# A decoder layer on eight cores: the values' bias row leaves TensorE, the softmax is divided before its transposes, and the first transfer and product come in two halves

## The chip, the cores and the metric

The kernel runs on the 8 cores of one Trainium2 chip, each core on its own two of the 16 batch rows; the cores exchange nothing. A time is the device time of the slowest core in microseconds (us). TensorE (PE) multiplies into PSUM; VectorE (DVE) and ScalarE (ACT) compute on SBUF and PSUM; GpSimd (POOL) on SBUF; SyncE (SP) issues most of the transfers. Each engine takes its own instructions in order, and engines wait for each other on semaphores.

## What is computed

x is (16, 56, 256); the context is (16, 1500, 256), with a mask per context position. Everything is float32.

```python
# self-attention: 16 query heads, 8 key and value heads of 16, rotary embedding, the 28 keys of highest routing kept per head
x = layernorm(x + attn(x))
#   attn: softmax(where(top_k(sigmoid(x @ Wr + br)), rope(x @ Wq + bq) . rope(x @ Wk + bk) / 4, -inf)) @ (x @ Wv + bv) @ Wo + bo
# cross-attention over 1500 positions, scores clipped to +-50, then its own layernorm with gain
x = layernorm(x + xattn(x, ctx, mask))
# feed-forward with ternary weights and 8-bit activations: rmsnorm, up, silu, down, gain
x = layernorm(x + ffn(x))
```

## The kernel before

Each core holds its two rows of the batch as 128 partitions (two slots of 64, 56 of each used). The program is one `build` with a block per engine; the order of the work on each engine is written out by hand, and what an engine waits for is a semaphore named after its producer.

**The front.** SP issues the loads in order: `first_sb` (the transposed x and the query and key weights, 512 KB in one transfer, L433), `consts_sb` (routing weights, constants, value weights), the first context chunk in two halves, the cross key weights, and then the further context chunks and weights. PE starts with `keep_warm` (L705), WARM_FIRST = 11 products of a constant tile that nobody reads, then `queries_keys` (L463, two float32 products of 384 columns, each of which shows as two instructions, and the bias product L466), `route` (L473) and `self_values` (L523, with the bias product of one row L525). DVE rotates queries and keys (L1054 to L1060), starts the routing (L1007, L1009), PE transposes the rotated rows (`turn_queries_keys`, L481 and L483), DVE spreads the keys into `kbd` (L1063), ACT copies `qT` (L865), and PE makes the self-attention's scores (L494) and adds the mask (L511).

**The pieces.** Beside this PE works through the cross-attention's keys and values. The context comes in 6 chunks of 500 positions (3 per batch row); each is split into a high and a low part (`chi` by ACT or POOL, `clo` by DVE in `split_low`, L983), and each chunk gives 6 pieces: two of keys (L619) and four of values (L624). A piece is three rounds of products (high x high, high x low, low x high), the third needing the chunk's low part. `parts(first, last, rounds)` and `pieces(first, last)` place them in PE's order; ACT copies each finished piece out of PSUM (`take_pieces`, L816 for keys, L819 for values). The first 17 pieces (BEFORE) stand among the self-attention's steps, the others in the cycles.

**The self-attention's middle.** DVE subtracts the maxima into `pe` (L1079), ACT exponentiates in place (L843), PE transposes the exponentials (`turn_exponentials`, L533), ACT copies them to `pT` (L878), PE multiplies with the values (`self_products`, L545). Meanwhile DVE sums (L1084), takes the reciprocals (L1086), widens them to a 128x256 tile `st_wide` (L1088); PE transposes that (`turn_reciprocals`, L554), ACT copies it (`recT`, L882), and DVE multiplies the products with it into `oT` (L1093). Then PE projects (`self_project`, L562), DVE and POOL normalise to `x1`, PE transposes it (`turn_rows`, L569), ACT copies `x1T` (L889), and PE makes the cross queries (`cross_queries`, L578), which DVE (L1038) and ACT (L895) spread into `qbd`.

**The cycles.** 12 cycles follow, each with two tiles of 125 context positions: PE makes the scores (L655), some pieces, and the weighted sums of the two tiles before (`weigh`, L681); ACT exponentiates (L854), DVE clips (L1169). In between DVE works off `down_magnitudes` (L990), `split_low` of chunks 4 and 5 and the ternary weights, in the cycles that tuples at the top of the file name. The out projection, the feed-forward and the last normalisation end the program.

## Time and profile before

| | us |
|---|---|
| median of 3 runs (98.59 to 98.75) | 98.65 |
| the profiled execution, slowest core's time | 98.74 |
| its span, first to last instruction, core 3 | 96.9 |
| spans of the eight cores | 95.9 to 96.9 |
| busy on core 3: PE, weight loads, DVE | 88.5, 69.1, 63.3 |
| busy on core 3: ACT, POOL | 54.9, 19.3 |

The profile is that of one execution. The chain of work that ended last is followed back from the last instruction: PE holds 77% of it, transfers 5%, DVE 3%, waits on nothing that the profile shows 9%. In the chain a line is a start, a duration and who worked; the timeline gives the same with the tile's name, shape and count, and in brackets how long the engine had stood idle and what released it. A duration in the timeline covers the whole flight of an instruction, and neighbours overlap; the chain counts from one end to the next.

### The profile page before, as it was taken

What the parts mean: (1) busy time and instruction counts of PE and PEld (TensorE: products, weight loads), DVE (VectorE), ACT (ScalarE), POOL (GpSimd) and SP (SyncE); (2) the same over time, 40 slices, a digit from 0 to 9 for tenths busy, and PEclk for the clock granted to TensorE, in tenths of its full rate; (3) what the DMA queues carried; (4) which work ended last, traced back from release to release, by engine and by line L of the source; (5) the groups of instructions that cost most, each with busy time, mean ns of one, the idle gap of its engine ahead of it and who ended that gap; (6) DMA issues with size and microseconds to landing.
All of it is one profiled execution on the core that took longest, in us unless ns stands there. A gap on an engine that the chain in (4) does not pass through costs nothing.

```text
span 96.9 us, 3680 instructions; the slowest of 8 cores (95.9 to 96.9 us)
## 1 busy us (share of the span) xinstructions
PE 88.5 (91%) x1614; PEld 69.1 (71%) x1614; DVE 63.3 (65%) x155; ACT 54.9 (57%) x97; POOL 19.3 (20%) x25
## 2 busy tenths in 40 slices
PE   5959999999999999999999999999999999988800
PEld 2324798898878987887788778789989954435700
DVE  5205885956160825659728799999697785877660
ACT  4103493795539978885765876875775620019200
POOL 7956690410046400000000000000000000350020
PEclk9999999999999999999999999999999999999998
DMA  2899999999982000000000000000000000000001
GB/s 28 246 251 325 285 351 265 323 336 320 313 241 115 0 0 7 0 10 0 7 0 7 0 7 7 0 7 0 7 0 7 7 0 0 0 0 7 0 0 47
DMA packets 2879, 8.54 MB, mean 88 GB/s; under 512 B 447, under 2 KB 1071, under 8 KB 2608
## 3 DMA queue, kind: packets, MB, share of 16 engines
q1 hardware_dynamic: 2792, 8.25, 27.9%
q8 instruction: 13, 0.21, 0.9%
q10 hardware_dynamic: 72, 0.06, 0.2%
q14 instruction: 2, 0.02, 0.1%
HBM read 8.20 MB, written 0.11 MB: 86 GB/s over the span
## 4 chain that ended last, share of the span: by engine, by line
PE 77%; issue 9%; DMA 5%; DVE 3%; POOL 2%; POOLq 1%; DVEq 0%
PE SC L619 15%; PE SC L624 15%; PE SC L655 13%; PE A L681 11%; DMA first_sb<-in_first 5%; PE A L624 5%; PE A L619 3%; POOL small L972 2%; PE SC L463 2%; PE A L699 1%; PE A L523 1%; PE A L693 1%; PE SC L533 1%; PE SC L554 1%; PE SC L578 1%
## 5 line engine op out<-in xcount | busy, mean ns | idle before, releaser
L854 ACT ACTIVATE P<-SC,mbias,mscale 125x896 f32<-125x896 f32 (+1 forms) x25 | 25.3, 1066 | 11.0 <-PE SC L655 11.0
L1169 DVE TENSOR_SCALAR P<-P 125x896 f32<-125x896 f32 (+1 forms) x25 | 15.1, 607 | 9.6 <-ACT P L854 9.3
L655 PE MATMUL SC<-qbd,kst 32*125 32x112 f32 x384 | 13.7, 279 | 0.0
L972 POOL TENSOR_TENSOR small<-small,neg_half 128x1 f32<-128x1 f32 x4 | 2.2, 553 | 57.2 <-DVE small L1233 49.6
L655 PEld LDWEIGHTS SC<-qbd,kst 32*125 32x125 f32 x384 | 11.5, 183 | 1.3 <-ACT P L854 0.4
L681 PEld LDWEIGHTS A<-P,v 125*32 125x32 f32 x768 | 10.1, 110 | 2.6 <-issue 1.8
L681 PE MATMUL A<-P,v 125*32 125x56 f32 x768 | 11.7, 214 | 0.0
L705 PE MATMUL SC<-warm_w 128*128 128x512 bf16 x37 | 9.9, 425 | 1.1 <-DVE warm_w L1041 1.1
L705 PEld LDWEIGHTS SC<-warm_w 128*128 128x128 bf16 x37 | 3.9, 107 | 6.1 <-issue 1.9
L624 PE MATMUL SC<-wv_hi,chi 128*125 128x256 f32 x36 | 7.7, 303 | 0.0
L983 DVE TENSOR_TENSOR clo<-craw,chi 128x1000 fp32r<-128x1000 f32 x5 | 6.2, 1240 | 1.5 <-ACT chi L830 1.5
L816 ACT ACTIVATE kst<-SC,consts_sb 128x500 f32<-128x500 f32 x10 | 6.6, 675 | 0.8 <-PE SC L619 0.7
L624 PE MATMUL SC<-wv_lo,chi 128*125 128x256 f32 x36 | 6.9, 283 | 0.0
L624 PE MATMUL SC<-wv_hi,clo 128*125 128x256 f32 x36 | 6.8, 280 | 0.0
L619 PE MATMUL SC<-chi,wk_hi 128*128 128x500 f32 x20 | 6.8, 427 | 0.0
L619 PE MATMUL SC<-clo,wk_hi 128*128 128x500 f32 x20 | 6.1, 395 | 0.0
L619 PE MATMUL SC<-chi,wk_lo 128*128 128x500 f32 x20 | 6.0, 390 | 0.0
L624 PEld LDWEIGHTS SC<-wv_hi,chi 128*125 128x125 f32 x36 | 5.3, 186 | 0.8
L819 ACT COPY v<-SC 125x256 f32<-125x256 f32 x16 | 5.2, 377 | 0.4 <-PE SC L624 0.3
L624 PEld LDWEIGHTS SC<-wv_hi,clo 128*125 128x125 f32 x36 | 5.3, 186 | 0.0
L624 PEld LDWEIGHTS SC<-wv_lo,chi 128*125 128x125 f32 x36 | 5.3, 186 | 0.0
L931 POOL MEMSET v<- 128x3072 f32 x2 | 5.3, 2657 | 0.0
(197 smaller groups left out, 145.0 us busy)
## 6 DMA issues: line engine op xcount, KB each, us to landing
craw<-in_ctx_in SPq DMA_DIRECT2D x5, 500.0 KB, 9.5
up_raw<-in_w_up SPq DMA_DIRECT2D x1, 1024.0 KB, 14.5
down_raw<-in_w_down SPq DMA_DIRECT2D x1, 1024.0 KB, 16.4
rl<-in_rows_late SPq DMA_DIRECT2D x1, 640.0 KB, 10.1
first_sb<-in_first SPq DMA_DIRECT2D x1, 512.0 KB, 5.3
wo<-in_w_o SPq DMA_DIRECT2D x2, 256.0 KB, 10.1
half<-in_values SPq DMA_DIRECT2D x1, 506.0 KB, 6.9
wk_raw<-in_w_k SPq DMA_DIRECT2D x1, 256.0 KB, 7.6
```

The costliest lines, as they stand in the source:

```text
L619: mm = te.matmul(bank[:, 0:CH].rearrange("p (h n) -> p h n", h=2), wk[wi][:, k, 128 * r:128 * r + 128], c[:, n % CS, :, k, :], start=first ...
L624: mm = te.matmul(bank[0:CT, 0:D], c[:, n % CS, half, k, at_half:at_half + CT], wv[wi][:, k, :], start=first, stop=last)
L655: mm = te.matmul(S[rg][0:CT, n:n + PAIR], kst[b][rows_g, r, CT * (i + h):CT * (i + h) + CT], qbd[rows_g, b, r, :, :], start=h == r == 0, s ...
L681: mm = te.matmul(A[b][32 * g:32 * g + 32, SEQ * (2 * k + e):SEQ * (2 * k + e) + SEQ], v2[b][0:CT, i, p, 2 * e:2 * e + 2, :], P[t % PR][:, ...
L705: te.matmul(bank[:, 0:512], warm_w[:, :], spread(warm_w[:, :], 1, 4), start=True, stop=True)
L816: se.activation(kst[b][:, r, CH * c:CH * c + CH], bank[:, 0:CH], ACT.Identity, bias=kc[:, C_BK2 + r:C_BK2 + r + 1]).then_inc(k_ready, 1)
L819: se.copy(v2[b][0:CT, TPC * c + r - 2, :, 0:4:3, :], bank[0:CT, 0:D].rearrange("p (g e d) -> p g e d", e=2, d=HD)).then_inc(v_ready, 1)
L854: se.activation(o[:, :, q0:q1], S4[0:CT, :, n + q0:n + q1], ACT.Exp, bias=mbias[:, t:t + 1], scale=mscale[:, t:t + 1]).then_inc(p2_exp, 1)
L931: ge.memset(v2[b][:, :, :, 1:3, :], 1.0).then_inc(set_den, 1)
L972: ge.tensor_tensor(o, of, power[:, :], ALU.pow).then_inc(pow_done, 1)
L983: ve.tensor_tensor(clo[:, n % CS, :, :, :], raw(n), chi[:, n % CS, :, :, :].bitcast(F32), ALU.subtract).then_inc(clo_ready, 1)
L1169: ve.tensor_scalar(part, part, EXP_MAX, EXP_MIN, ALU.min, ALU.max).then_inc(p2_clip, 1)
```

## The change

- The values' bias is no longer a product of one row (L525). It is added after the attention: DVE adds it, per partition, when it copies the products out of PSUM into `oT`, in two halves. The bias lies in two new columns of `consts`.
- The exponentials in `pe` are divided by their sums before PE transposes them: DVE multiplies `pe` (128x896) in place by the reciprocals. `turn_reciprocals`, its widened tile and ACT's copy go.
- PE's order in the middle: pieces 6 to 9 now lie before the transposes of the exponentials, piece 10 between these and the products, piece 11 before the projection, 12 and 13 before the transposes of `x1`, only 14 after them. ACT's order follows. DVE's low part of chunk 2 comes after `oT`.
- The first transfer is two transfers of 256 KB, one for each half of the contraction, each with its semaphore; the first product's two halves wait for one each. 7 warming products stand ahead of the first half and 2 between the halves, where 11 stood ahead.
- The cross queries are made for the 112 columns in use, not 128.
- Chunk 4's low part moves from cycle 2 to cycle 1 on DVE, one step of the magnitudes from cycle 1 to cycle 2.

```diff
--- before.py
+++ after.py
@@ -55,9 +55,9 @@
 LATE = (2, 1, 2, 1, 2, 1, 1, 1, 2, 2, 2, 2)
-DOWN_MAGNITUDES = (0, 1, 1, 2)
+DOWN_MAGNITUDES = (0, 1, 2, 2)
 FIRST_LATE = 3
-LOWS = {4: 2, 5: 4}
+LOWS = {4: 1, 5: 4}
 SUMS_AT = 3
 TERNARY_AT = (5, 5, 6, 6, 7, 9, 9, 10)
 FINISH_AT = (7, 8)
@@ -65,7 +65,7 @@
 GAIN_AT = 8
-WARM_FIRST, WARM_OUT, WARM_NORM = 11, 3, 23
+WARM_FIRST, WARM_SECOND, WARM_OUT, WARM_NORM = 7, 2, 3, 23
 SCALE = float(HD) ** -0.5
 CLIP = 50.0
 EXP_MAX = float(np.exp(np.float64(CLIP)))
@@ -75,18 +75,18 @@
 QB = 127.0
-R_BV1, R_BO1 = 384, 512
+R_BO1 = 384
 R_BO2, R_LNG, R_LNB, R_NW, R_FG, R_LATE = 0, 256, 512, 768, 1024, 1280
 K_ID, K_DH, K_COS, K_SIN = 0, 128, 144, 160
 C_BQ2, C_BK2, C_BV2, C_BR, C_RS = 176, 178, 180, 182, 183
-C_HALF, C_BQ2H = 184, 186
-K_ALL = 188
+C_HALF, C_BQ2H, C_BV1 = 184, 186, 188
+K_ALL = 190
 L_K, L_V = KD * 32, KD * 32 + K_ALL
 L_ALL = L_V + KD * 128
-F_QK, F_ALL = KD * 128, KD * 512
+F_X, F_ROW = 128, 512
 H_ALL = KD * D + KD * HC
@@ -168,7 +168,7 @@
             def early(name, shape, dt=F32):
                 return lent.enter_context(nc.sbuf_tensor(name, shape, dt))
-            first_sb = early("first_sb", [128, F_ALL])
+            first_sb = early("first_sb", [128, KD, F_ROW])
             half0 = early("half0", [128, H_ALL])
             half1 = early("half1", [128, KD, HC])
             wk_raw = early("wk_raw", [128, KD * D])
@@ -197,15 +197,13 @@
             st_max = early("st_max", [128, NH])
             st_sum = early("st_sum", [128, NH])
             st_rec = early("st_rec", [128, NH])
-            st_wide = early("st_wide", [128, D])
-            recT = early("recT", [128, D])
             stats1 = early("stats1", [128, 6])
             mv1 = early("mv1", [128, 2])
             table = early("table", [128, 1])
             eps1 = early("eps1", [128, 1])
             rstd1 = early("rstd1", [128, 1])
-        xTt = first_sb[:, 0:F_QK].rearrange("p (k n) -> p k n", k=KD)
-        w1 = first_sb[:, F_QK:F_ALL].rearrange("p (k n) -> p k n", k=KD)
+        xTt = first_sb[:, :, 0:F_X]
+        w1 = first_sb[:, :, F_X:F_ROW]
         wv_raw = half0[:, 0:KD * D]
         c0_raw = [half0[:, KD * D:H_ALL].rearrange("p (k n) -> p k n", k=KD), half1[:, :, :]]
         pe4 = pe[:, :].rearrange("p (g j k) -> p g j k", g=NKV, j=2)[:, :, :, 0:SEQ]
@@ -237,7 +235,7 @@
         turned = [A[0], A[1], W[0], S[0]]
-        first_in = sem("first_in")
+        first_in = [sem(f"first_in{k}") for k in range(KD)]
         consts_in = sem("consts_in")
         brow_in = sem("brow_in")
         wk_in = sem("wk_in")
@@ -296,12 +294,10 @@
         p1_exp = sem("p1_exp")
         p1_sum = sem("p1_sum")
         p1_rec = sem("p1_rec")
-        p1_wide = sem("p1_wide")
+        p1_normed = sem("p1_normed")
         pT_ready = sem("pT_ready")
         pTa_copied = sem("pTa_copied")
         pTb_copied = sem("pTb_copied")
-        recT_ready = sem("recT_ready")
-        recT_copied = sem("recT_copied")
         oT_ready = sem("oT_ready")
         oT_copied = sem("oT_copied")
         o1_ready = sem("o1_ready")
@@ -430,7 +426,8 @@
                     sp.wait_ge(clo_ready, n - CR)
                 sp.dma_start(raw(n), ctx_in[n - 1, :, :, :, :]).then_inc(c_in[(n - 1) % CR], 16)
-            sp.dma_start(first_sb[:, :], first).then_inc(first_in, 16)
+            for k in range(KD):
+                sp.dma_start(first_sb[:, k, :], first[:, F_ROW * k:F_ROW * k + F_ROW]).then_inc(first_in[k], 16)
             sp.dma_start(consts_sb[:, :], consts).then_inc(consts_in, 16)
             sp.dma_start(half0[:, :], values_0).then_inc(half_in[0], 16)
             sp.dma_start(half1[:, :, :], ctx_0b).then_inc(half_in[1], 16)
@@ -458,9 +455,11 @@
         def _(te):
             def queries_keys():
-                te.wait_ge(first_in, 16)
                 for k in range(KD):
+                    te.wait_ge(first_in[k], 16)
                     te.matmul(S[2][:, 0:384], xTt[:, k, :], w1[:, k, :], start=k == 0, stop=False)
+                    if k == 0:
+                        keep_warm(S[0], WARM_SECOND)
                 te.wait_ge(set_ones, 1)
                 te.wait_ge(brow_in, 16)
                 te.matmul(S[2][:, 0:384], ones[0:1, :], brow[0:1, 0:384], start=False, stop=True).then_inc(qk_ready, 1)
@@ -516,19 +515,17 @@
             def self_values():
                 for b in range(B):
-                    for k in range(KD + 1):
+                    for k in range(KD):
                         for j in range(2):
-                            o = A[1][SLOT * j:SLOT * j + SLOT, 128 * b:128 * b + 128]
-                            if k < KD:
-                                te.matmul(o, xTt[:, k, SLOT * b:SLOT * b + SLOT], wv1[:, k, :], start=k == 0, stop=False)
-                            else:
-                                mm = te.matmul(o, ones[0:1, 0:SLOT], brow[0:1, R_BV1:R_BO1], start=False, stop=True)
+                            mm = te.matmul(A[1][SLOT * j:SLOT * j + SLOT, 128 * b:128 * b + 128],
+                                           xTt[:, k, SLOT * b:SLOT * b + SLOT], wv1[:, k, :],
+                                           start=k == 0, stop=k == KD - 1)
                 mm.then_inc(v1_ready, 1)
             def turn_exponentials():
                 te.wait_ge(s1_sub, 2)
-                te.wait_ge(p1_exp, 2)
+                te.wait_ge(p1_normed, 1)
                 for g in range(NKV):
                     mm = te.transpose(S[g // 4][:, 128 * (g % 4):128 * (g % 4) + 128],
                                       pe[:, 128 * g:128 * g + 128], ident)
@@ -546,18 +543,10 @@
                                        pT[:, g, SLOT * b:SLOT * b + SLOT], start=True, stop=True)
                 mm.then_inc(oT_ready, 1)
-            def turn_reciprocals():
-
-
-                te.wait_ge(p1_wide, 1)
-                for h in range(2):
-                    mm = te.matmul(S[2][:, 128 * h:128 * h + 128], st_wide[:, 128 * h:128 * h + 128], ident, start=True, stop=True)
-                mm.then_inc(recT_ready, 1)
-
             def self_project():
                 te.wait_ge(wo_in, 16)
-                te.wait_ge(oT_copied, 1)
+                te.wait_ge(oT_copied, KD)
                 for k in range(KD):
                     mm = te.matmul(S[1][:, 0:D], oT[:, k, :], wo[:, k, :], start=k == 0, stop=k == KD - 1)
                 mm.then_inc(o1_ready, 1)
@@ -575,8 +564,9 @@
                 te.wait_ge(x1T_copied, 1)
                 for j in range(KD):
                     for k in range(KD):
-                        mm = te.matmul(S[3 - 3 * j][:, 0:128], wq2[:, k, 128 * j:128 * j + 128],
-                                       x1T[:, k, :], start=k == 0, stop=k == KD - 1)
+                        mm = te.matmul(S[3 - 3 * j][:, 0:PAIR], wq2[:, k, 128 * j:128 * j + 128],
+                                       x1T[:, k, :].rearrange("p (b q) -> p b q", b=B)[:, :, 0:SEQ],
+                                       start=k == 0, stop=k == KD - 1)
                     mm.then_inc(q2_ready, 1)
             products = ((0, 0), (1, 0), (0, 1))
@@ -721,18 +711,16 @@
             parts(3, 4, range(3))
             masks()
             parts(4, 6, range(3))
-            parts(6, 8, (0,))
+            parts(6, 8, range(3))
+            parts(8, 10, range(3))
             turn_exponentials()
-            parts(6, 8, (1, 2))
-            parts(8, 10, (0,))
+            pieces(10, 11)
             self_products()
-            turn_reciprocals()
-            parts(8, 10, (1, 2))
-            pieces(10, 11)
+            pieces(11, 12)
             self_project()
-            pieces(11, 13)
+            pieces(12, 14)
             turn_rows()
-            pieces(13, 15)
+            pieces(14, 15)
             cross_queries()
             pieces(15, BEFORE)
             for c in range(CYCLES):
@@ -872,24 +860,21 @@
             take_pieces(0, 4)
             self_exponentials(0)
             self_exponentials(1)
-            take_pieces(4, 6)
+            take_pieces(4, 10)
             for h, copied in enumerate((pTa_copied, pTb_copied)):
                 se.wait_ge(pT_ready, h + 1)
                 se.copy(pT[:, 4 * h:4 * h + 4, :].rearrange("p g n -> p (g n)"), S[h]).then_inc(copied, 1)
-            take_pieces(6, 8)
             split_high(2)
-            se.wait_ge(recT_ready, 1)
-            se.copy(recT[:, :], S[2][:, 0:D]).then_inc(recT_copied, 1)
-            take_pieces(8, 10)
-            take_pieces(10, 11)
+            take_pieces(10, 12)
             magnitudes(0)
-            take_pieces(11, 13)
+            take_pieces(12, 13)
             magnitudes(1)
+            take_pieces(13, 14)
             se.wait_ge(x1T_ready, 1)
             se.copy(x1T[:, :, :].rearrange("p j n -> p (j n)"), S[2][:, 0:256]).then_inc(x1T_copied, 1)
-            take_pieces(13, 15)
+            take_pieces(14, 15)
             magnitudes(2)
-            src = S[0][:, 0:128].rearrange("p (b q) -> p b q", b=B)[:, :, 0:SEQ]
+            src = S[0][:, 0:PAIR].rearrange("p (b q) -> p b q", b=B)
             se.wait_ge(q2_ready, 2)
             for e in range(2):
                 se.activation(qbd[:, :, 1, e, :], src, ACT.Identity, bias=kc[:, C_BQ2H + e:C_BQ2H + e + 1],
@@ -1032,7 +1017,7 @@
             def queries():
-                src = S[3][:, 0:128].rearrange("p (b q) -> p b q", b=B)[:, :, 0:SEQ]
+                src = S[3][:, 0:PAIR].rearrange("p (b q) -> p b q", b=B)
                 ve.wait_ge(q2_ready, 1)
                 for e in range(2):
                     ve.tensor_scalar(qbd[:, :, 0, e, :], src, kc[:, C_BQ2:C_BQ2 + 1], kc[:, C_HALF + e:C_HALF + e + 1],
@@ -1085,12 +1070,13 @@
             ve.wait_ge(p1_sum, 1)
             ve.reciprocal(st_rec[:, :], st_sum[:, :]).then_inc(p1_rec, 1)
             ve.wait_ge(p1_rec, 1)
-            ve.tensor_copy(st_wide[:, :].rearrange("p (h d) -> p h d", d=HD), spread(st_rec[:, :], 2, HD)).then_inc(p1_wide, 1)
+            ve.tensor_tensor(pe3, pe3, spread(st_rec[:, :], 2, SEQ), ALU.mult).then_inc(p1_normed, 1)
+
+            ve.wait_ge(oT_ready, 1)
+            for k in range(KD):
+                ve.tensor_scalar(oT[:, k, :], S[0][:, 128 * k:128 * k + 128], kc[:, C_BV1 + k:C_BV1 + k + 1], None, ALU.add)\
+                  .then_inc(oT_copied, 1)
             split_low(2)
-
-            ve.wait_ge(oT_ready, 1)
-            ve.wait_ge(recT_copied, 1)
-            ve.tensor_tensor(rcos[:, 0:D], S[0][:, 0:D], recT[:, :], ALU.mult).then_inc(oT_copied, 1)
             ve.wait_ge(o1_ready, 1)
             ve.wait_ge(xb_ready, 1)
@@ -1328,10 +1314,12 @@
     for b in range(B):
         consts[32 * b:32 * b + NH, C_BR] = a["L0_attn_br"]
     consts[:, C_RS] = a["L0_xattn_residual_scale"]
+    groups = np.arange(NKV).reshape(2, 4).repeat(32, 1)
+    consts[:, C_BV1:C_BV1 + 2] = a["L0_attn_bv"].reshape(NKV, HD)[groups, p[:, 0] % HD].T
     consts[:, C_HALF:C_HALF + 2] = p // HD % 2 == np.arange(2)
     consts[:, C_BQ2H:C_BQ2H + 2] = np.where(p // HD % 2 == np.arange(2), a["L0_xattn_bq"].reshape(2, 128).T[:, 1:2], 0)
-    wq_k = by_partition(np.concatenate([a["L0_attn_Wq"][:, order], a["L0_attn_Wk"]], 1)).reshape(128, -1)
+    wq_k = by_partition(np.concatenate([a["L0_attn_Wq"][:, order], a["L0_attn_Wk"]], 1))
     shared = {
         "consts": np.concatenate([flat(w_r), consts, flat(a["L0_attn_Wv"])], 1),
         "w_k": flat(a["L0_xattn_Wk"].T),
@@ -1340,7 +1328,7 @@
         "w_o2": by_partition(a["L0_xattn_Wo"].T),
         "w_up": flat(a["L0_ffn_weight_up"].T),
         "w_down": flat(a["L0_ffn_weight_down"].T),
-        "rows_early": np.concatenate([a["L0_attn_bq"][order], a["L0_attn_bk"], a["L0_attn_bv"], a["L0_attn_bo"]]),
+        "rows_early": np.concatenate([a["L0_attn_bq"][order], a["L0_attn_bk"], a["L0_attn_bo"]]),
         "rows_late": np.concatenate([a["L0_xattn_bo"], a["L0_xattn_ln_gamma"], a["L0_xattn_ln_beta"],
                                      a["L0_ffn_norm_weight"], a["L0_ffn_gamma"]]),
     }
@@ -1356,9 +1344,9 @@
              "w_down", "rows_early", "rows_late")
     feeds = []
     for core in range(CORES):
-        first = [by_partition(padded[core].T).reshape(128, -1), wq_k]
+        first = np.concatenate([by_partition(padded[core].T), wq_k], 2)
         values_0 = [flat(a["L0_xattn_Wv"].T), context[core, 0, :, 0].reshape(128, -1)]
-        own = {"x": padded[core], "first": np.concatenate(first, 1), "values_0": np.concatenate(values_0, 1),
+        own = {"x": padded[core], "first": first.reshape(128, -1), "values_0": np.concatenate(values_0, 1),
                "ctx_0b": context[core, 0, :, 1], "ctx_in": context[core, 1:], "mask": mask[core]}
         own = {k: np.ascontiguousarray(v) for k, v in own.items()}
         feeds.append({f"in_{k}": (own | shared)[k] for k in names})
```

## Rows read from the trace of the kernel before

**Rows 1.** The cores: span and mean granted TensorE clock.

```profile
core 2: 96.9 us, clock 0.994
core 3: 96.9 us, clock 0.996
core 4: 95.9 us, clock 0.990
```

**Rows 2.** Chain that ended last, core 4: start us, us, what.

```profile
5.61 1.29 PE SC L463 x4
...
32.41 1.07 PE SC L655 x32
```

**Rows 3.** Chain that ended last, core 2.

```profile
1.06 4.88 PE SC L705 x11
5.93 1.90 PE SC L463 x4
...
22.20 0.64 PE SC L554 x4
...
33.41 1.07 PE SC L655 x32
```

**Rows 4.** Chain that ended last, core 3, the slowest.

```profile
0.74 5.25 DMA first_sb<-in_first
...
9.38 0.36 PE A L525 x4
...
10.69 0.37 PE SC L481 x2
...
15.55 2.94 PE SC L619 x12
...
21.92 0.53 PE SC L554 x3
...
22.94 0.94 PE SC L624 x8
...
28.85 0.24 PE SC L569 x2
...
31.18 0.89 PE SC L578 x8
```

**Rows 5.** Timeline, core 3, front: start, us, instruction, [idle before <- releaser].

```profile
1.06 3.96 PE L705 MATMUL SC<-warm_w 128*128 128x512 bf16 x11 [1.06 <-DVE warm_w L1041]
...
6.04 1.56 PE L463 MATMUL SC<-first_sb 128*128 128x384 f32 x4 [1.02 <-DMA first_sb<-in_first]
...
7.30 0.15 DVE L1048 TENSOR_SCALAR nbr<-consts_sb 128x1 f32<-128x1 f32 x1 [4.37 <-DMA consts_sb<-in_consts]
```

**Rows 6.** Timeline, core 3: rotation, routing, keys, first self-attention scores.

```profile
9.59 0.56 DVE L1060 TENSOR_TENSOR qkr<-qkr,rcos 128x384 f32<-128x384 f32 x1
...
10.32 0.50 DVE L1009 RECIPROCAL sg<-A 64x56 f32<-64x56 f32 x1
...
11.21 0.39 DVE L1063 TENSOR_TENSOR kbd<-SC,consts_sb 128x224 f32<-128x224 f32 x1 [0.39 <-PE SC L483]
...
11.74 0.64 PE L494 MATMUL SC<-kbd,qT 32*64 32x112 f32 x32
```

**Rows 7.** Timeline, core 3: DVE after the exponentials.

```profile
19.09 1.08 DVE L1084 TENSOR_REDUCE st_sum<-pe 128x16 f32<-128x896 f32 x1
...
20.49 0.30 DVE L1088 COPY st_wide<-st_rec 128x256 f32<-128x256 f32 x1
```

**Rows 8.** Timeline, core 3: chunk 4's low part and PE's load behind it.

```profile
44.88 1.19 DVE L983 TENSOR_TENSOR clo<-craw,chi 128x1000 fp32r<-128x1000 f32 x1
...
46.12 0.30 PEld L619 LDWEIGHTS SC<-clo,wk_hi 128*128 128x128 f32 x2 [0.28 <-DVE clo L983]
```

**Rows 9.** Timeline, core 3: ACT's copy of a key piece and of x1T.

```profile
28.89 0.68 ACT L816 ACTIVATE kst<-SC,consts_sb 128x500 f32<-128x500 f32 x1 [0.69 <-PE SC L619]
...
30.08 0.36 ACT L889 COPY qkr<-SC 128x256 f32<-128x256 f32 x1
```

## The prediction, made before the change was run

> **What bounds the kernel now.** I read the cores first, then the chain of work that ended last on three of them, then the timelines of VectorE (DVE), ScalarE (ACT) and TensorE (PE) at the places that the edits touch. The cores end within 1.0 us of each other; the slowest two, 2 and 3, decide the time [rows 1]. From the first product on, the chain is one unbroken run of PE instructions; no transfer stands in it after 6 us. A lead won early is kept: core 4 ends its first product at 5.61 + 1.29 = 6.90, core 2 at 5.93 + 1.90 = 7.83, the first cross scores L655 start at 32.41 against 33.41, and the spans are 95.9 and 96.9 [rows 1 to 3]. So each microsecond taken from PE's queue ahead of the cross attention should arrive at the end, unless a wait takes its place.
>
> The front has two bounds. On core 3 PE waits for the first transfer, which lands at 0.74 + 5.25 = 5.99 [rows 4]. On core 2 no such wait is in the chain: the eleven warming products, queued ahead of it, hold PE until 5.93, 0.443 us each, and then the first product takes 1.90 us where core 4 needs 1.29 for the same four instructions [rows 2, 3]. That is PE at the lower of its two clock levels (1.2 GHz) for part of it. If x is that part, x/2 + (1.90 - x) = 1.29, so x = 1.22 and the clock rose near 7.15.
>
> **Front: first transfer and product in halves, 7 + 2 warming products for 11.** Core 2 after: seven warming products end at 1.06 + 7 x 0.443 = 4.16. The first half of the product is two instructions at low clock, 1.29 us (all four take 1.29 at full clock), to 5.45 if its data is there; two warming products to 6.34; the second half runs 0.81 at low clock to 7.15, which does 0.405 of its 0.645, and ends at 7.39. That is **-0.44** against 7.83. On core 3 half of the product, two of the four instructions that take 1.56 from 6.04 [rows 5], then lies ahead of the second landing: -0.64 or a little less, the two warming products being in the way. The landing of the first half is not in the trace; it lies between half of the 5.25, 0.74 + 2.6 = 3.4, and the whole's 5.99. I take about 4, since core 2 shows no wait for the whole at 5.93. The second half should land where the whole did: the same bytes in the same queue, and the transfer behind it (consts), issued apart, is waited for only until 7.30, 1.3 us later [rows 5], so a further transfer in the queue does not pay its 5.25 again. SP issues one transfer more; all behind it wait for the queue's bytes anyway, so I cost that at nothing. If that cover is gone, each load moves by one issue, and the context's first halves, wanted by PE from about 11 us, become late.
>
> **Values without the bias row.** Four products L525 go, two chain pieces of 0.36, 0.72 in all [rows 4]. Behind them PE transposes the rotated queries and keys (L481 at 10.69), which DVE finishes at 9.59 + 0.56 = 10.15 [rows 4, 6]. PE without the bias rows would be there at 9.97, so it waits to about 10.22: 0.47 is left. Then the next wait comes closer: kbd (L1063) must follow the reciprocal L1009, which ends at 10.82, so it can run from 10.85 to 11.24 instead of 11.21 to 11.60, and the scores L494 that need it start 0.14 after it, at 11.38 instead of 11.74 [rows 6]. So **-0.37**; bounds 0.20 and 0.72. Queued behind PE's wait are the first four context products, which have slack before the scores.
>
> **Division ahead of the transposes.** Removed from PE: L554, 0.64 on core 2; on core 3 it spans 21.92 to 22.94, 1.02, with an issue gap inside [rows 3, 4]. Removed off the path: ACT's copy of the turned reciprocals. DVE loses a copy of 0.30 at 20.49 and gains a multiplication of 128x896. Nearest rows: the reduction over the same 896 elements, 1.08, and the subtraction of 128x1000, 1.19 [rows 7, 8]; the 128x384 addition, 0.56, scaled by size gives 1.31 [rows 6]. I take 1.08, the same size on the same tile: 20.49 to 21.57, PE released at 21.65. PE now has the pieces 4 to 9 ahead of the transposes: 2.94 for twelve L619 and 24 L624 at 0.94/8, 2.82, so it is there at 15.55 + 5.76 = 21.31 [rows 4]. It waits **0.34** (0.57 with the 1.31). Behind that wait stand the transposes, piece 10 and all that follows. Net **-0.30** on core 2, -0.68 on core 3. The other moves hide: ACT's two copies of the transposes run beside piece 10; the two bias additions (128x128 each, less than two of L1063's 0.39 [rows 6]) run beside piece 11, 1.47 us like half of L619's 2.94, and would cost 0.8 without that cover. The low part of chunk 2, now behind them on DVE, is wanted only in the third round of piece 12, over a microsecond later. SP issues transfer 5 some 2 us later, which waits for that low part, behind two transfers that are still queued.
>
> **ACT ahead of the cross queries.** Only one piece (14) instead of two now stands between PE's transposes of x1 and the cross queries. ACT must first take piece 13 (0.68), which it can start when PE ends it, just before those transposes, then copy x1T, 0.36 [rows 9]. From the end of piece 13, PE has two transposes (0.24) and six L624 (0.71): 0.95; ACT needs the copy of 0.68 less an overlap of a tenth, 0.36 and twice 0.05 for the releases: 1.05. PE waits **+0.10**; bounds 0 and 0.4.
>
> **Cross queries on 112 columns.** Eight instructions, 0.89 now, 0.111 each [rows 4]. By columns they fall by an eighth, -0.11; if loading the 128 weight columns sets the pace, nothing. I take -0.05. The Trainium skill (TensorE: Matmul & The Clock Gate, LDWEIGHTS) has a load cost that goes by the weight's columns; for 128 that would be 107 ns and would leave next to nothing of this. No run here separates the two.
>
> **Chunk 4's low part a cycle earlier.** PE's weight load at 46.12 stood 0.28 behind this subtraction, which ended near 46.07 [rows 8]. I take half, **-0.13** (0 to -0.28), since loads stand a little apart in any case; DVE has room in the cycle before, where one magnitude step makes place for it.
>
> **Sum on core 2:** -0.44 - 0.37 - 0.30 + 0.10 - 0.05 - 0.13 = -1.19; core 3 falls by more. The profiled execution took 98.74 with a span of 96.9, 0.09 above the median of 98.65. So 97.55 for it, 97.46 against the median: I say **97.5**.
>
> **Rivals.**
> *Waits on DVE and ACT take the middle's gain* (0.14). With 1.31 for the multiplication, 0.4 ahead of the cross queries, 0.20 for the bias rows and nothing from the queries and chunk 4, the sum is -0.44 - 0.20 - 0.07 + 0.40 = -0.31: 98.3; half way there, 97.9. For it: both waits come out as short differences of long sums. Against: the terms are alike on cores 2 and 3.
>
> *The second half lands later* (0.08). The halving doesn't do what it says: if the second piece follows the first as consts follows the first transfer now, 1.3 us behind [rows 5], on a core like 3 the product ends at 7.3 + 0.8 = 8.1, 0.3 later than now, and the rest, -0.75, gives 98.2. It decides from about 0.7 us later than now, where it passes core 2's 7.39. The Trainium skill (DMA: Bandwidth & Descriptors, the section on latency and its two cost components) gives each transfer a fixed cost of about 2.0 us, most of it completion; paid one after the other, that would be this rival. The landings now, 1.3 apart, speak against it.
>
> *The clock rises later* (0.10; the slow side). Now PE works without a gap from 1.06 until its product on core 2. With seven warming products it runs dry at 4.16 if the first half lands later, and again after the two. If that keeps PE at 1.2 GHz for longer on one core of eight, that core sets the time. The rise lay inside the warming products on core 3, which are done in 3.96 instead of 4.88, and near 7.15 on core 2 [rows 3, 5], so it can differ by some 3 us. A rise 3 us later than core 2's costs 1.5 us of PE work: 97.5 + 1.5 = 99.0. It decides from a rise 2.4 us later, where it has eaten the sum of 1.19. The Trainium skill (TensorE: Matmul & The Clock Gate, Part 1) says that the gate follows how busy PE has been and that its phase is not the kernel's; the spread over the cores agrees, and by it a gap before the rise is a risk. Against: core 3 stood idle for 1.02 before its first product and kept its clock [rows 5], though that was after the rise.
>
> **How the numbers follow.** Forecast 0.68, middle 0.14, late half 0.08, late clock 0.10. The forecast's own bounds (0.1 either way on the queries and chunk 4, 0.23 on the multiplication, 0.3 on ACT's wait, 0.35 on the bias rows) rarely add up: 97.0 to 98.0. The range takes in the middle and the late half, up to 98.4, and leaves out the late clock: 97.0 to 98.4. A measurement of this kernel can tell about 0.2%, 0.2 us, from no change, so faster is below 98.45. Faster 0.68 + 0.11 + 0.07 = 0.86; same 0.05; slower 0.09.
>
> **What would show it.** In the chain after: the first product in two pieces with warming products between; no bias row; transposes of the exponentials some 0.1 behind the end of the multiplication and 0.3 behind PE's last product; the cross queries just behind x1T's copy; the first cross scores 1.0 to 1.1 earlier on a core like 2, and the cycles as now but for 0.13. Wrong if the spans fall by under 0.5, if a core's mean clock falls below the 0.99 of now, if the multiplication takes over 1.3, or if PE waits for context halves near 11 us.

## The result and the profile after

The change made the kernel slower: a median of 99.35 us (98.77 to 102.05, 20 runs) against 98.76 for the kernel before beside it (20 runs), ratio 1.0048 with a 95% interval of 1.0029 to 1.0067. Forecast was 97.5 (97.0 to 98.4). Ratios leave out most executions in which some cores were granted a lower clock for a stretch, medians don't, and since of e1 below six of 13 executions were free of it, of e10 five of 14 and of e2 none, those three are read by the stages of the cores that it spared.

The spans of the cores of [rows 1] after the change, and of core 1:

```profile
core 1: 97.2 us, clock 0.988
core 2: 96.7 us, clock 0.992
core 3: 96.7 us, clock 0.994
core 4: 97.0 us, clock 0.994
```

Core 1 is now the slowest, and the profiled execution took 99.02. Core 4, which had the shortest span with 95.9, is 1.1 us longer. The chain that ended last, on core 3 (for [rows 4]):

```profile
1.06 3.17 PE SC L695 x7
4.22 1.48 PE SC L460 x2
5.70 0.85 PE SC L695 x2
6.55 0.81 PE SC L460 x2
...
20.18 1.10 DVE pe L1073
21.42 1.06 PE SC L530 x8
...
24.48 1.57 PE A L609 x6
...
29.69 0.68 ACT kst L804
30.77 1.12 PE SC L567 x8
```

The front looks as forecast: seven warming products, half the product, two warming products, the other half, done at 7.36. In the middle DVE and ACT now stand in the chain, which before was PE alone from the pieces on. On core 4 the chain begins with a transfer instead of the warming products:

```profile
2.10 7.51 DMA half<-in_values
9.66 0.80 POOL chi L929
10.55 1.28 POOL wv_lo L922
11.83 1.68 POOL clo L932
13.65 1.18 PE A L614 x8
14.94 0.70 PE SC L510 x32
```

So GpSimd sets the masks there. On core 1 the chain has the same transfer and the same two POOL steps.

The stages, as starts on PE in us, means over the eight cores of each profile (e3 to e8 are experiments below; the last row is the distance of the masks from the first cross scores):

| | before | after | e3 | e5 | e6 | e7 | e8 |
|---|---|---|---|---|---|---|---|
| queries and keys turned (L481) | 10.43 | 9.81 | 9.72 | 9.25 | 9.48 | 9.50 | 9.93 |
| self-attention's scores (L494) | 11.56 | 11.05 | 10.89 | 10.49 | 10.74 | 10.85 | 11.05 |
| masks (L511) | 14.71 | 14.53 | 14.31 | 14.10 | 14.20 | 14.37 | 14.32 |
| masks to cross scores (L655) | 18.24 | 18.71 | 18.19 | 18.68 | 18.35 | 17.94 | 17.92 |

(The last figure of e8 is the mean of cores 2 and 4 to 7, the undisturbed ones.) From before to after the front's lead shrinks from 0.62 to 0.50 to 0.18, the middle loses 0.47, and from the cross scores to the end 63.55 becomes 63.42. The mean span rises by 0.16, from 96.50 to 96.66, the slowest core's by 0.20, from 96.95 to 97.15. The forecast had -0.81, -0.25 and -0.13.

How far can these rows be trusted? The last one well: it is 18.18 to 18.21 on seven cores before (18.58 on core 3) and 18.67 to 18.71 on seven after (18.89 on core 1). The first three come from one execution each, and they move: e2 below, whose front is that of before, has 9.65, 10.82 and 14.13, and e5, the changed kernel once more, lies 0.43 to 0.56 ahead of its own first profile. They go with the rise of PE's granted clock to its upper level (2.4 GHz), which by the clock record of the traces comes at 3.8 to 7.0 us, core by core, in the mean at 5.8 before, 6.2 after, 4.5 in e2 and 4.9 in e5. So the front is best compared on two cores with the same rise, 7.04: core 2 before and core 4 after. They end the first product at 7.84 and 7.48, turn queries and keys at 10.86 and 10.09, start the scores at 11.98 and 11.22 and the masks at 15.13 and 14.94: leads of 0.36, 0.77, 0.76 and 0.19.

### The profile page after: what moved, and what is told of

The parts are those of the page before. It is cut to its first block, busy times and chain, and to the rows that moved or that the text cites. A ratio compares the mean times of both kernels' runs of the same rounds, so it can differ in the third digit from the quotient of the medians.

```text
span 97.2 us, 3652 instructions; the slowest of 8 cores (96.3 to 97.2 us)
## 1 busy us (share of the span) xinstructions
PE 88.3 (91%) x1600; PEld 68.5 (70%) x1600; DVE 64.9 (67%) x156; ACT 54.9 (57%) x96; POOL 18.7 (19%) x25
## 4 chain that ended last, share of the span: by engine, by line
PE 62%; issue 9%; DVE 9%; DMA 8%; POOL 5%; ACT 2%; SPq 1%; POOLq 1%; DVEq 0%
PE SC L645 13%; PE SC L609 12%; PE SC L614 12%; PE A L671 11%; DMA half<-in_values 8%; PE A L609 3%; POOL small L957 2%; PE A L614 2%; POOL clo L932 2%; DVE pe L1073 1%; POOL wv_lo L922 1%; DVE pe L1064 1%; PE A L689 1%; DVE st_max L1062 1%; PE SC L567 1%
```

## The experiments

The first four ran on one chip (before: 98.81), e5 to e8 on another (98.62), e9 and e10 on the first again (98.67).

**e1_front: the first transfer and product in halves, nothing else.**

```diff
-            sp.dma_start(first_sb[:, :], first).then_inc(first_in, 16)
+            for k in range(KD):
+                sp.dma_start(first_sb[:, k, :], first[:, F_ROW * k:F_ROW * k + F_ROW]).then_inc(first_in[k], 16)
...
-WARM_FIRST, WARM_OUT, WARM_NORM = 11, 3, 23
+WARM_FIRST, WARM_SECOND, WARM_OUT, WARM_NORM = 7, 2, 3, 23
```

> The kernel before with the front alone changed: first transfer and product in halves, 7 + 2 warming products for 11. Theory A (the middle is what costs; the front is a gain that the context's first chunk on GpSimd and VectorE partly takes back): the query and key product ends some 0.4 us earlier on the mean core, the transposes of queries and keys too, the masks 0.1 to 0.3 earlier; 0.1 to 0.4 us faster than before. Rival B (the halved transfer delays everything queued behind it, and that is the loss): constants and context land 0.5 us or more later, the masks not earlier, 0.3 us or more slower.

Measured 99.57, ratio 1.0032 (0.9994 to 1.0069): no gain can be told, so Theory A's 0.1 to 0.4 isn't borne out; rival B's loss isn't either, since the constants land only 0.31 and the context 0.27 later. The masks stand 3.52 behind the scores in the mean, and 3.7 on cores 1, 2, 4 and 5.

**e2_middle: the division ahead of the transposes, PE's and ACT's new order; the bias row, the 128 columns and the front are kept.**

```diff
-                te.wait_ge(p1_exp, 2)
+                te.wait_ge(p1_normed, 1)
...
-            parts(6, 8, (0,))
+            parts(6, 8, range(3))
+            parts(8, 10, range(3))
             turn_exponentials()
```

> The kernel before with the middle alone changed: numerators divided ahead of their transposes, no turned reciprocals, the new order of the pieces; the bias row stays a product, the cross queries stay at 128 columns, the front is that of before. Theory A: from the end of the masks to the first cross scores some 18.05 us instead of 17.6, so 0.4 to 0.5 us slower than before, with a wait of some 0.4 ahead of the transposes of the exponentials and one ahead of the cross queries. Rival B: the middle is the 0.2 to 0.3 gain that was predicted.

Measured 100.33, ratio 1.0137 (1.0094 to 1.0180). By the stages of cores 2 to 7, masks to cross scores takes 18.7: the new middle alone makes the loss of 0.5 in this stage.

**e3_no_middle: the changed kernel with the middle of before; the values' bias is added behind the multiplication with `recT`.**

```diff
-                te.wait_ge(p1_normed, 1)
+                te.wait_ge(p1_exp, 2)
...
+            ve.tensor_tensor(rcos[:, 0:D], S[0][:, 0:D], recT[:, :], ALU.mult).then_inc(oT_scaled, 1)
```

> The changed kernel with its middle as it was before: turned reciprocals and the old order of pieces, with the values' bias added by VectorE in two instructions behind the multiplication by the reciprocals. Front, values, 112 columns and the moved low part stay changed. Theory A: 0.3 to 0.7 us faster than before, masks to cross scores 17.5. Rival B: as slow as the changed kernel, 0.3 to 0.5 slower than before.

Measured 98.14, ratio 0.9932 (0.9909 to 0.9956): faster than both kernels, with masks to cross scores back at 18.19.

**e4_values: of the change only the bias row's removal and the 112 columns.**

```diff
-                    for k in range(KD + 1):
+                    for k in range(KD):
...
-                            else:
-                                mm = te.matmul(o, ones[0:1, 0:SLOT], brow[0:1, R_BV1:R_BO1], start=False, stop=True)
```

> The kernel before without the values' bias row (the bias is added by VectorE behind the multiplication by the reciprocals) and with the cross queries on 112 columns; front, middle and the low parts as before. The prediction has -0.37 - 0.05 for these. Theory A: the transposes of queries and keys 0.4 earlier, but the masks only 0.1 to 0.3, since VectorE's low part of the first half chunk then runs beside GpSimd's work and both take longer; 0.1 to 0.3 us faster. Rival B: the full 0.4.

Measured 98.22, ratio 0.9942 (0.9923 to 0.9962). So the bias row's step alone brings some 0.4 to 0.8 us: rival B's 0.4 or more, and Theory A's 0.1 to 0.3 fails. The 112 columns have no part in it: in e3 and e4 the eight products of the cross queries take 0.88 us in the chain on every core, 0.89 before. e3, which has the halves and chunk 4's low part besides, is only 0.001 lower: in that company no gain of the halves can be told.

**e5_after_again: the changed kernel beside e6 to e8.**

> The changed kernel itself, on the same chip as the three runs beside it. Both theories: 99.2 +- 0.2 us, 0.5% over the kernel before; from the masks to the first cross scores 18.7 us as the mean of the cores (18.24 before), from the first scores to the masks 3.5 (3.16 before).

Measured 98.83, ratio 1.0047 (1.0018 to 1.0077). The time is below the 99.0 to 99.4 expected, as the kernel before is faster on this chip too; the loss against it is the 0.5% expected. Masks to cross scores takes 18.68, scores to masks 3.61. Next, where the middle's time goes. On core 3 of the changed kernel, in PE's timeline:

```profile
20.44 0.63 PE L614 MATMUL SC<-wv_hi,clo 128*125 128x256 f32 x4
21.42 1.06 PE L530 MATMUL SC<-consts_sb,pe 128*128 128x128 f32 x8 [0.35 <-DVE pe L1073]
...
30.22 0.40 PE L614 MATMUL A<-wv_hi,clo 128*125 128x256 f32 x2
30.77 1.12 PE L567 MATMUL SC<-qkr,wq 128*128 128x112 f32 x8 [0.16 <-ACT qkr L874]
```

Two waits in brackets, 0.35 and 0.16. (`qkr` shares its memory with x1T.)

**e6_x1T_first: ACT copies x1T before it takes piece 13.**

```diff
-            take_pieces(13, 14)
             se.wait_ge(x1T_ready, 1)
             se.copy(x1T[:, :, :].rearrange("p j n -> p (j n)"), S[2][:, 0:256]).then_inc(x1T_copied, 1)
-            take_pieces(14, 15)
+            take_pieces(13, 15)
```

> The changed kernel, with one order turned on ScalarE: it copies x1T before it takes piece 13. Theory A (TensorE's waits for other engines, with the slow start behind each, took the middle's gain): the wait of 0.16 to 0.2 us ahead of the cross queries goes and their eight instructions fall from 1.12 to about 1.0, so masks to cross scores 18.4 to 18.5 and the time 0.2 to 0.3 lower than the changed kernel's. Rival B (the loss is in the order of the pieces itself, and a wait removed here returns at the cross scores): 18.7 and the same time within 0.1.

Measured 98.56, ratio 1.0014 (0.9987 to 1.0041); masks to cross scores 18.35, 0.33 less. The stage shrinks a little more than Theory A had it, the time, 0.27 below e5's, as it had it, and rival B falls.

**e7_no_waits: e6, and the multiplication in two halves.**

```diff
-                te.wait_ge(p1_normed, 1)
                 for g in range(NKV):
+                    if g % 4 == 0:
+                        te.wait_ge(p1_normed, g // 4 + 1)
...
-            ve.tensor_tensor(pe3, pe3, spread(st_rec[:, :], 2, SEQ), ALU.mult).then_inc(p1_normed, 1)
+            for h in range(2):
+                heads_h = slice(NKV * h, NKV * h + NKV)
+                ve.tensor_tensor(pe3[:, heads_h, :], pe3[:, heads_h, :], spread(st_rec[:, heads_h], 2, SEQ),
+                                 ALU.mult).then_inc(p1_normed, 1)
```

> The kernel of the run before, and the multiplication by the reciprocals made in two halves of eight heads, the first four transposes waiting for the first half alone. Theory A: the first half is done 0.5 us earlier, the wait of 0.35 to 0.4 ahead of the transposes goes, and with it 0.13 of their slow start: masks to cross scores 17.9 to 18.0 us, 0.75 less than the changed kernel, and 0.25 less than with the middle of before (18.19); time 98.4 to 98.5. Rival B: the second half of the transposes waits in its place, 18.4 and 98.9.

Measured 98.19, ratio 0.9961 (0.9936 to 0.9986); masks to cross scores 17.94, as Theory A had it, and rival B falls. The time is 0.2 below what A expected. The same places on core 0:

```profile
20.10 0.63 PE L615 MATMUL SC<-wv_hi,clo 128*125 128x256 f32 x4
20.61 1.10 PE L531 MATMUL SC<-consts_sb,pe 128*128 128x128 f32 x8
...
29.44 0.40 PE L615 MATMUL A<-wv_hi,clo 128*125 128x256 f32 x2
29.68 1.12 PE L568 MATMUL SC<-qkr,wq 128*128 128x112 f32 x8
```

Both brackets are gone. From start to start the distances fall from 0.98 to 0.51 and from 0.55 to 0.24: the waits of 0.35 and 0.16 cost 0.47 and 0.31, since the products overlap where no wait stands between them (0.63 long, the next starts 0.51 behind). The cross queries keep their 1.12, where a fall to 1.0 was expected: what the wait cost lay ahead of them.

**e8_whole: e7 with the first transfer and product whole and eleven warming products, as before.**

```diff
-            for k in range(KD):
-                sp.dma_start(first_sb[:, k, :], first[:, F_ROW * k:F_ROW * k + F_ROW]).then_inc(first_in[k], 16)
+            sp.dma_start(first_sb[:, :], first).then_inc(first_in, 16)
...
-WARM_FIRST, WARM_SECOND, WARM_OUT, WARM_NORM = 7, 2, 3, 23
+WARM_FIRST, WARM_OUT, WARM_NORM = 11, 3, 23
```

> The kernel of the run before, with the first transfer and product whole again and eleven warming products ahead of it. Theory A (the transfer in halves makes the loads behind it land later, the context's first half at 9.2 instead of 8.7 to 8.9, so that VectorE's subtraction of chunk 0 runs beside GpSimd's subtraction of the values' weights and both slow down): queries and keys are turned 0.3 to 0.4 later than in the run before, but first scores to masks takes 3.1 to 3.2 instead of 3.5, the subtraction 0.67 to 0.75 instead of up to 1.4, and the time is the same or up to 0.2 lower. Rival B (halves gain their 0.4 and nothing gives it back): masks 0.3 to 0.4 later and the time 0.3 to 0.4 higher.

Measured 98.21, ratio 0.9939 (0.9915 to 0.9964), the same as e7. In the two profiles queries and keys are turned 0.43 later, and the masks start 0.05 earlier: the gain of the halves is given back between the two. Two cores of eight, 5 and 6, have the slow subtraction, with 3.7 from scores to masks; the others have 0.73 and 3.1. In e7 six of eight collide. As to the cause, the landing is a weak part of Theory A: the context's first half lands at 8.84 here (mean of the cores) and at 8.75, 8.97 and 9.21 in e5, e6 and e7; over all profiles 8.79 with the whole transfer and 9.06 with the halves. What the halves do besides is to pull the queries and keys towards it.

The distance between the two decides, core by core. In the ten profiles that have both subtractions whole (before, after, e1 to e8; 80 cores), 35 cores turn queries and keys 1.1 us or more after that landing: 34 of them need 3.11 to 3.15 from scores to masks (the other, core 2 of e4, 4.06 with a clock that rose at 17.33). The 45 with a smaller distance need 3.25 to 4.18. They are 11 of the 32 cores with the whole transfer and 34 of the 48 with the halves: the collision isn't new, the halves make it more frequent.

In e8 PE has no wait in the middle on core 4, so its chain can be laid beside that of before, core 4. Before:

```profile
20.60 0.62 PE SC L545 x31
21.22 0.64 PE SC L554 x4
...
25.03 1.37 PE A L619 x6
...
30.09 0.89 PE SC L578 x8
```

and e8:

```profile
21.69 1.38 PE A L607 x6
23.06 0.62 PE SC L540 x30
23.68 1.57 PE A L607 x6
...
29.82 0.96 PE SC L565 x8
```

The turned reciprocals, 0.64, are gone, but the piece behind the products of 32 rows now takes 1.57 instead of 1.37: 0.20 of the 0.64 was the passage from narrow products back to full ones, which in both orders the work behind them pays. The cross queries take 0.96 on 112 columns here. That is no price of the columns, since e3 and e4 have 0.88 on 112: from the start of the first to the start of what follows, all cores of before, e3 and e4 have 0.81, and all of after 0.89, as have cores 2 to 7 of e2 on 128 columns. So the new middle costs these 0.07; why is open.

**e9_no_first_low: e7, with DVE's subtraction of the context's first half cut to 4 of each 250 columns.**

```diff
-            ve.tensor_tensor(clo[:, 0, 0, :, :], c0_raw[0], chi[:, 0, 0, :, :].bitcast(F32), ALU.subtract)\
+            ve.tensor_tensor(clo[:, 0, 0, :, 0:4], c0_raw[0][:, :, 0:4], chi[:, 0, 0, :, 0:4].bitcast(F32), ALU.subtract)\
```

> The changed kernel without its two waits in the middle (transfer still in halves), and VectorE's subtraction of the context's first half made for 4 of each 250 columns; the others stay zero, so that part of the low products is left out. Theory A (VectorE and GpSimd hold each other up there): GpSimd's subtraction of the second half falls from 1.70 to 1.26 or 1.27 us on every core, the routing ends 1.2 us earlier on the cores that had 1.38, and first scores to masks is 3.1 us on all eight, where it was 3.6 to 3.7 on six; masks 14.0 as the mean instead of 14.4, time 97.8 to 97.9. Rival C (the late landing itself makes TensorE wait for GpSimd's parts): the cores with a late first half keep 3.4 or more, time 98.1 to 98.2.

The rest of that part is zero, so this kernel leaves out some of the low products and shows only where time goes. Measured 97.78, ratio 0.9906 (0.9876 to 0.9936), as Theory A had it. What happens without a collision is seen in before, on core 4, in the timelines of POOL and DVE:

```profile
9.11 1.47 POOL L937 TENSOR_TENSOR wv_lo<-half,wv_hi 128x512 fp32r<-128x512 f32 x1
...
10.82 0.67 DVE L1067 TENSOR_TENSOR clo<-half,chi 128x500 fp32r<-128x500 f32 x1
...
11.36 1.26 POOL L947 TENSOR_TENSOR clo<-half,chi 128x500 fp32r<-128x500 f32 x1 [0.78 <-ACT chi L867]
```

In the changed kernel, core 4:

```profile
10.55 1.28 POOL L922 TENSOR_TENSOR wv_lo<-half,wv_hi 128x512 fp32r<-128x512 f32 x1
...
10.98 1.39 DVE L1052 TENSOR_TENSOR clo<-half,chi 128x500 fp32r<-128x500 f32 x1
...
11.80 1.70 POOL L932 TENSOR_TENSOR clo<-half,chi 128x500 fp32r<-128x500 f32 x1
```

and in e9, core 0:

```profile
10.15 1.28 POOL L922 TENSOR_TENSOR wv_lo<-half,wv_hi 128x512 fp32r<-128x512 f32 x1
10.20 1.25 DVE L1053 TENSOR_TENSOR clo<-half,chi 128x8 fp32r<-128x8 f32 x1
...
11.38 1.26 POOL L932 TENSOR_TENSOR clo<-half,chi 128x500 fp32r<-128x500 f32 x1
```

Eight columns take DVE 1.25 us here and 0.21 on core 5, where POOL has nearly done: DVE stands until POOL's subtraction ends at 11.43. With DVE's part small, POOL's second subtraction takes 1.24 to 1.27 on all eight cores. From scores to masks seven cores need 3.1 to 3.3 us, core 4 4.65, so the forecast of 3.1 on all fails, and the masks' mean is 14.42, not 14.0 (13.94 without cores 1 and 4). Core 4 shows another price of a late landing. Its first context product waits 1.22 for POOL's cast, and the windows (us; busy time of PE, PEld, DVE, ACT, POOL; granted clock, DMA share, GB/s) say what follows:

```profile
9.00:11.00 2.00, 0.77 (x5) 0.56 (x6) 1.25 (x5) 0.98 (x3) 0.89 (x2) 1.00 0.97 311
11.00:13.00 2.00, 2.00 (x39) 1.58 (x39) 1.75 (x11) 1.77 (x5) 2.00 (x2) 0.65 0.99 366
13.00:15.00 2.00, 2.00 (x11) 2.00 (x11) 0.25 (x1) 1.06 (x2) 1.44 (x2) 0.50 1.03 320
15.00:17.00 2.00, 2.00 (x43) 1.81 (x42) 0.20 (x1) 1.25 (x4) 0.00 (x0) 1.00 1.00 307
```

PE had been busy for 0.77 of two microseconds; then its clock fell to the lower level, 0.50 (1.2 GHz), and came back by 15. That core ended at 97.5, the median of the eight is 95.4. Core 1 is the other late one, with 97.1. There the first half landed at 4.85, and PE had stood 0.67 us behind its seven warming products:

```profile
4.89 1.65 PE L460 MATMUL SC<-first_sb 128*128 128x384 f32 x2 [0.67 <-DMA first_sb<-in_first]
...
7.19 1.48 PE L460 MATMUL SC<-first_sb 128*128 128x384 f32 x2
```

The granted clock rose to its upper level only at 8.93, the second half of the product took 1.48 (1.02 on core 3 of the changed kernel, where it rose at 6.76), and queries and keys were turned at 11.42, on the other cores at 8.64 to 9.91.

**e10_low_after_max: e7, with DVE's subtraction behind the routing's first step.**

```diff
-            ve.wait_ge(chi0_ready[0], 1)
-            ve.tensor_tensor(clo[:, 0, 0, :, :], c0_raw[0], chi[:, 0, 0, :, :].bitcast(F32), ALU.subtract)\
...
             for part in range(1, 6):
                 route(part)
+                if part == 1:
+                    ve.wait_ge(chi0_ready[0], 1)
+                    ve.tensor_tensor(clo[:, 0, 0, :, :], c0_raw[0], chi[:, 0, 0, :, :].bitcast(F32), ALU.subtract)\
```

> The changed kernel without its two waits in the middle (transfer still in halves), with VectorE's subtraction of the context's first half moved behind the first step of the routing (0.57 us). Theory A (of two such instructions the one that started first goes on and the other stands): on the cores where it starts in GpSimd's subtraction of the values' weights it now starts at that one's end, takes 0.7 to 0.9 instead of 1.38, and first scores to masks falls from 3.7 to 3.2 to 3.3; on the cores that had 0.73 it now starts just behind GpSimd's subtraction of the second half and stands for up to 1.2 us, 3.6 or more. Time 98.0 to 98.3. Rival D (both share the port evenly whichever starts first): 1.2 to 1.4 on all cores, 3.5 on all, 98.1.

Median 99.48, ratio 0.9987 (0.9951 to 1.0023): against the kernel before nothing can be told; 3.45 to 3.72 from scores to masks on all eight cores, where A had 3.2 to 3.3 for most. On core 2:

```profile
10.40 1.28 POOL L922 TENSOR_TENSOR wv_lo<-half,wv_hi 128x512 fp32r<-128x512 f32 x1
...
11.28 0.94 DVE L1056 TENSOR_TENSOR clo<-half,chi 128x500 fp32r<-128x500 f32 x1
...
11.64 1.71 POOL L932 TENSOR_TENSOR clo<-half,chi 128x500 fp32r<-128x500 f32 x1
...
13.50 0.47 PE L615 MATMUL A<-wv_hi,clo 128*125 128x256 f32 x2 [0.18 <-POOL clo L932]
...
13.81 0.83 DVE L1003 TENSOR_SCALAR negm<-sg 64x56 bf16<-64x56 f32 x1
```

The rule of who stands holds: DVE, begun second, ends 0.54 after POOL's first subtraction, as it does on core 4 of the changed kernel (12.37 against 11.83). But POOL's second subtraction then stands behind DVE's and takes 1.70 or 1.71 on every core, and PE waits for that one. The collision was moved, not removed; even the routing's last step, 0.27 on core 4 of the changed kernel, takes 0.83 beside POOL's next subtraction. The even sharing of rival D doesn't fit a DVE instruction that takes 0.66 on core 0 and 1.24 on core 1.

## Why the prediction was wrong, step by step

**Front in halves, -0.44: near at its place, wrong at the end.** On the two cores with the same rise of the clock the first product ends 0.36 earlier (7.48, where 7.39 was worked out; the rise, worked out as 7.15 on core 2, was at 7.04), and with the bias row 0.76 of -0.81 is there at the scores. The step that failed is the first paragraph's rule, that what leaves PE's queue arrives at the end unless a wait takes its place, applied without looking for that wait beyond the first scores. The front's next wait is the masks. Ahead of them in PE's queue are the context products, which need POOL's parts of the first context chunk, and the masks themselves need DVE's routing, which is queued behind DVE's subtraction in that chunk; both hang on a transfer that the halves don't bring forward. Pulled ahead, DVE's subtraction meets POOL's, 0.67 becomes 1.39 and 1.26 becomes 1.70 (e8 takes the halves away, e9 DVE's part). [rows 3, 4] were read for PE alone. "Which have slack before the scores", said of the context products, was true of the scores and not of the masks behind them.

A second step put a term at nothing: "SP issues one transfer more", costed at nothing. The constants land at 6.23 in the mean of the four profiles with the whole transfer and at 6.96 in the eight with halves, and on 15 of these 64 cores that is after the product with its bias has ended, by up to 1.01 us (on 1 of 32 with the whole). PE's routing product then waits for them, as on core 1 of the changed kernel:

```profile
8.19 0.42 PE L472 MATMUL A<-first_sb,consts_sb 128*32 128x64 f32 x8 [0.30 <-DMA consts_sb<-in_consts]
```

The context's first half, 0.27 later in the same means, is near the sign of being wrong that the last lines named, PE waiting for context halves: its transfer begins the chain on cores 1 and 4.

**Values without the bias row, -0.37: right alone.** e4 has 0.4 to 0.8 with its interval; and core 5 of e4 and core 7 of before, with rises of the clock at 6.39 and 6.33 and first products that end at 7.51 and 7.49, start the scores at 11.28 and 11.63 and the masks at 14.40 and 14.79. But its gain and the halves' don't add up: both spend the same slack ahead of the first half's landing. Of -0.81 together, -0.19 is left at the masks on the two cores with the same rise, -0.18 in the means.

**Division ahead of the transposes, -0.30: nothing won.** 0.64 for L554 was mis-sized: [rows 3] shows four instructions, but 0.20 of them belongs to the change of product shape and moved to piece 11; 0.44 was to be had. The wait of 0.34 was nearly right as a bracket (0.35), but cost 0.47. So the term is about zero.

**ACT ahead of the cross queries, +0.10: mis-sized.** The bracket is 0.16 and the cost 0.31 to 0.33, inside the bounds of 0 to 0.4. **112 columns, -0.05:** nothing, as e3 and e4 show; the 0.07 that the cross queries take longer comes with the new middle. **Chunk 4's low part, -0.13:** 63.55 to 63.42, right (e4, which lacks it, has 63.52).

So of the miss in the profiles, +0.16 of mean span where -1.19 was forecast (on core 2), 0.63 lies in the front and 0.72 in the middle.

**The rivals.** *Waits on DVE and ACT take the middle's gain* was the true one for the middle, priced too low because no wait was charged with the overlap it breaks. With -0.44 for L554, 0.47 and 0.31 for the waits and 0.07 for the cross queries, the middle comes to +0.41 by its own steps; measured is +0.47. *The second half lands later* is false: the first half of the transfer lands at 3.93 and the second at 5.02 in the mean, where the whole did at 5.06; but what comes behind it lands later, as said. *The clock rises later* is false for the profiled execution of the changed kernel, with rises at 3.8 to 7.0 before and after and mean clocks of 0.988 to 0.998. But e9, whose front is the same, has it on core 1, by the steps that the rival names: the warming products run dry at 4.2, the product stays slow, and the core ends 1.7 behind the median. Core 4 of e9 has its mechanism once more, where PE waits for the context's halves. A late rise isn't the halves' alone: on core 2 of e4, with the whole transfer landing at 6.58, it came at 17.33 and the span was 101.0. In which share of the changed kernel's executions a late rise sets the time was not counted.

Four versions beat both kernels: e3 (0.9932), e4 (0.9942), e7 (0.9961) and e8 (0.9939). Their intervals overlap and they ran on two chips, so their order isn't shown; that e7's middle, 0.25 shorter than e3's, shows no gain in the ratios is open.

## What to carry to other kernels

When a stage is pulled forward, follow every input of its end, not only the next instruction's, and ask which transfer they hang on and whether the edit delays it; a gain ends at the first of them that hasn't moved, and two edits that spend the same slack must not be added. Compare stages of two profiles only where the clock rose at the same time, or over many cores. Charge a new wait with the distance from start to start of the products around it, 0.12 to 0.15 us more here than the bracket shows, and take a removed product's worth from the distance between its neighbours, not from its own duration. An intermediate result that one engine makes and the next takes can be handed over in halves: that alone turned this middle from 18.35 to 17.94.

## What the runs showed of the hardware

VectorE's and GpSimd's subtractions of operands in SBUF hold each other up: of the two the one that began first goes on, the other stands until it has ended (DVE's eight columns 1.25 us instead of 0.21; POOL's subtraction 1.70 instead of 1.26). The maxima and replacements of the routing stayed at 0.20 to 0.22 and 0.19 to 0.20 us in all profiles, though POOL was at work beside nearly all of them. The Trainium skill (SBUF — State Buffer, "Who interferes with whom") has this as a rule: the pair of ports that the two share is an exclusive lock, a DVE instruction with two inputs in SBUF contends with a GpSimd instruction that reads SBUF, and the order of issue decides who blocks. The traces agree (1.25 for 0.21, 1.70 for 1.26), and the prediction should have asked it of the front. On core 4 of e9 PE's granted clock fell to 0.50 (1.2 GHz) from 11.6 to 15.0 us, behind two microseconds in which PE was busy for 0.77, with a stand of 1.22. A piece of 1.37 us took 1.57 behind products of 32 rows.
